# Order and sizes of the first loads, and the order of K and V in the first two blocks

**Profiler page.** One profiled execution on the slowest core, in us unless ns is written; L12 is line 12 of the kernel. 1 busy time (PEld: TensorE's weight loads), 2 busy tenths in 40 slices (PEclk: granted clock), 3 DMA queues, 4 the chain that ended last, 5 costly groups with the idle time before them and its releaser, 6 DMA issues.

```text
span 2086.9 us, 30398 instructions; the slowest of 8 cores (2077.2 to 2086.9 us)
## 1 busy us (share of the span) xinstructions
PE 2021.6 (97%) x11760; PEld 1043.6 (50%) x11760; DVE 566.4 (27%) x1334; ACT 488.4 (23%) x639; POOL 149.2 (7%) x364
## 2 busy tenths in 40 slices
PE   5999999999998999999999999999998999999997
PEld 2444466666665444444444444444444754444456
DVE  0111144445556412212212212122122530303033
ACT  0110088777785101001001001001002410000002
POOL 3000000000000000000000000000000000000001
PEclk9999999999999999999999999999999999999999
DMA  9885133333325355455455455455453743747359
GB/s 153 140 129 94 30 62 77 72 72 73 81 55 92 61 97 98 84 97 97 84 98 96 84 98 96 84 98 94 85 98 79 127 105 70 159 81 156 73 126 311
DMA packets 92812, 207.00 MB, mean 99 GB/s; under 512 B 11776, under 2 KB 51712, under 8 KB 87680
## 3 DMA queue, kind: packets, MB, share of 16 engines
q0 software_dynamic: 34816, 141.74, 39.3%
q1 hardware_dynamic: 57856, 63.32, 10.8%
HBM read 294.31 MB, written 24.12 MB: 153 GB/s over the span
## 4 chain that ended last, share of the span: by engine, by line
PE 88%; DMA 5%; DVE 2%; ACT 2%; issue 1%; POOL 1%; DVEq 0%; SPq 0%; ACTq 0%; POOLq 0%
PE PS L181 88%; DMA AR<-xkv 2%; ACT AR L437 2%; DMA AR<-scr_h 1%; DMA scr_h<-wmt 1%; POOL AR L219 1%; DMA AR<-WdownP 1%; DMA out<-AR 0%; DVE AR L484 0%; DVE AR L451 0%; DMA AR<-AR 0%; DVE AR L371 0%; DVE stat L882 0%; DVE stat L495 0%; DVE AR L528 0%
## 5 line engine op out<-in xcount | busy, mean ns | idle before, releaser
L181 PE MATMUL PS<-AR 128*128 128x512 bf16 (+4 forms) x11296 | 1979.0, 334 | 45.6 <-DMA AR<-WkT 21.0
L181 PEld LDWEIGHTS PS<-AR 128*128 128x128 bf16 x11296 | 1005.0, 98 | 994.5 <-issue 87.3
L437 ACT ACTIVATE AR<-PS,negc 128x1024 bf16<-128x1024 f32 (+7 forms) x384 | 322.8, 865 | 100.3 <-PE PS L181 91.1
L786 ACT ACTIVATE AR<-PS,sgate 128x512 bf16<-128x512 f32 x128 | 88.0, 687 | 825.5 <-PE PS L181 825.5
L790 DVE SCALAR_TENSOR_TENSOR AR<-PS,scombo,AR 128x512 bf16<-128x512 f32 x128 | 96.1, 751 | 445.4 <-ACT AR L786 445.4
L741 DVE CAST AR<-PS 128x512 bf16<-128x512 f32 x128 | 88.5, 692 | 276.0 <-PE PS L181 276.0
L635 POOL DMA_DIRECT2D AR<-WupT x64 | 33.8, 529 | 838.2 <-PE PS L181 838.2
L451 DVE TENSOR_TENSOR AR<-AR,maskb 128x128 bf16<-128x128 bf16 x256 | 52.3, 218 | 117.7 <-ACT AR L437 117.5
L891 DVE TENSOR_TENSOR a_b<-PS,AR 128x512 f32<-128x512 f32 (+1 forms) x16 | 9.7, 622 | 271.5 <-PE PS L181 267.8
L1000 ACT ACT_TABLE_LOAD x1 | 1.3, 1283 | 349.3 <-DVE mv L998 349.3
L276 DVE TENSOR_TENSOR AR<-PS,AR 128x512 bf16<-128x512 f32 x32 | 21.8, 690 | 221.0 <-PE PS L181 221.0
(11 more groups left out here) (72 smaller groups left out, 319.0 us busy)
## 6 DMA issues: line engine op xcount, KB each, us to landing
AR<-WupT POOLq DMA_DIRECT2D x64, 512.0 KB, 6.8
AR<-WgateT POOLq DMA_DIRECT2D x64, 512.0 KB, 11.0
AR<-WdownP POOLq DMA_DIRECT2D x32, 1024.0 KB, 10.2
AR<-AR SPq DMA_DIRECT2D x256, 64.0 KB, 4.9
AR<-xkv POOLq DMA_DIRECT2D x6, 2048.0 KB, 22.1
AR<-WqT POOLq DMA_DIRECT2D x16, 512.0 KB, 6.6
AR<-xtok SPq DMA_DIRECT2D x16, 512.0 KB, 4.3
scr_h<-AR SPq DMA_DIRECT2D x32, 256.0 KB, 2.3
```

Of the source, the lines that this page charges most:

```text
L181: return pe.matmul(o, lhsT, rhs, start=start, stop=stop, skip_group_check=True)
L437: et = p.inc(ac.activation(ebuf[:, :, cs:], sps[:, :, cs:], AF.Exp, bias=negc[:, 0:1], scale=INV_SQRT_D), "ac")
L786: at = p.inc(ac.activation(gsl[k], bank(2 + k), AF.Silu, bias=0.0, scale=sgate[:, c:c + 1]), "ac")
```

**Old kernel.**

| what | value |
|---|---|
| time, median of 3 runs | 2091.55 us (2090.55 to 2092.16) |
| the profiled execution | 2087.97 us; span of its slowest core 2086.9 us |
| spans of the 8 cores | 2077.2 to 2086.9 us |
| PE (TensorE matmul) busy | 2021.6 us, 97% of the span |
| share of PE in the chain that ended last | 88%; DMA 5% |
| PE idle for DMA of WkT | 21.0 us |
| median time from issue to landing: x0, Wk, Wv pieces of 256 KB | 22.1, 23.0, 24.3 us |
| the same: x1 pieces of 512 KB | 47.6 us |

**Reference program.**

```python
kg = jnp.einsum('bse,ged->bgsd', x, Wk) + bk[None, :, None, :]
vg = jnp.einsum('bse,ged->bgsd', x, Wv) + bv[None, :, None, :]
k = jnp.repeat(kg, per, axis=1)
v = jnp.repeat(vg, per, axis=1)
scores = jnp.einsum('bhqd,bhkd->bhqk', q, k) * (1.0 / np.sqrt(d))
```

**Patch.** The loads of x0 and Wk come in turn in five pieces each, of 2, 4, 4, 4 and 2 chunks kc; then x1 in the same five pieces; then Wv in four, of 2, 4, 5 and 5 chunks. K's bias has a semaphore of its own and is the first load on SyncE's queue; the other small constants wait there for the first piece of Wv. TensorE does K of block 0 and of block 1 piece by piece, in banks 0 to 3 and 4 to 7, then V of both blocks for each piece of Wv, in the same eight banks. The loads of blocks 3 and 4 are both issued when V of both blocks is done. Blocks from 2 on are as before.

```diff
-        for dst, src in [(bkc[:, :], bk_col), (bvr, bv_row), (bqc[:, :], bq_col),
+        consts = []
+        for dst, src in [(bvr, bv_row), (bqc[:, :], bq_col),
                          (suug[:, :], su_ug), (sudp[:, :], su_dp), (wsup[:, :], ws_up),
                          (wsgt[:, :], ws_gate)]:
-            cst = p.inc(sy.dma_start(dst, src[:, :]), "cst", 16)
+            consts.append((dst, src))
+        def piece(dst, src, part, name):
+            lo, hi = part[0] * 512, part[1] * 512
+            return p.inc(gp.dma_start(dst[:, lo:hi], src[:, lo:hi]), name, 16)
...
-        for q in range(8):
-            x0.append(piece(xs[0], xkv[0], q, 8, "x0"))
-            wkt.append(piece(wk_sb, WkT, q, 8, "wk"))
-            wvt.append(piece(wv_sb, WvT, q, 8, "wv"))
-        for q in range(4):
-            x1.append(piece(xs[1], xkv[1], q, 4, "x1"))
+        parts = [(0, 2), (2, 6), (6, 10), (10, 14), (14, 16)]
+        vparts = [(0, 2), (2, 6), (6, 11), (11, 16)]
+        for q, part in enumerate(parts):
+            x0.append(piece(xs[0], xkv[0], part, f"x0{q}"))
+            wkt.append(piece(wk_sb, WkT, part, f"wk{q}"))
+        for q, part in enumerate(parts):
+            x1.append(piece(xs[1], xkv[1], part, f"x1{q}"))
+        for q, part in enumerate(vparts):
+            wvt.append(piece(wv_sb, WvT, part, f"wv{q}"))
+        bk_tok = p.inc(sy.dma_start(bkc[:, :], bk_col[:, :]), "bkc", 16)
+        p.w(sy, wvt[0])
+        for dst, src in consts:
+            cst = p.inc(sy.dma_start(dst, src[:, :]), "cst", 16)
...
-            p.w(ac, cst, tok)
+            p.w(ac, bk_tok, tok)
...
-        for b in range(NBLK):
+        for b, toks in enumerate((x0, x1)):
+            for q, (lo, hi) in enumerate(parts):
+                p.w(pe, toks[q], wkt[q] if b == 0 else None)
+                for g in range(4):
+                    for kc in range(lo, hi):
+                        inst = k_mm(4 * b + g, g, xs[b], kc)
+                    if hi == KC:
+                        evac_k(4 * b + g, p.inc(inst, "pe"), g, b)
+        for q, (lo, hi) in enumerate(vparts):
+            p.w(pe, wvt[q])
+            for b in range(2):
+                for tt in range(4):
+                    bk = 4 * b + tt
+                    p.w(pe, free[bk])
+                    for kc in range(lo, hi):
+                        inst = v_mm(bk, tt, xs[b], kc)
+                    if hi == KC:
+                        ptok = p.inc(inst, "pe")
+                        evac_v(bk, ptok, b * 4 + tt)
+        x_load(3, ptok)
+        x_load(4, ptok)
+        for b in range(2, NBLK):
             x = xs[b % 3]
```

More of the change, by code:

```diff
@@ L133, in build_nc @@
         p = Prog(nc, stack)
-        p.sem("pe", "dv", "ac", "pl", "cst", "cw", "xq")
+        p.sem("pe", "dv", "ac", "pl", "cst", "bkc", "cw", "xq")
         p.sem(*[f"xk{i}" for i in range(3)], *[f"x0{i}" for i in range(8)],
-              *[f"x1{i}" for i in range(4)], *[f"wk{i}" for i in range(8)],
+              *[f"x1{i}" for i in range(5)], *[f"wk{i}" for i in range(8)],
               *[f"wv{i}" for i in range(8)], "wq0", "wq1",
@@ L287, in v_mm @@
                       wv_sb[:, kc * 512:(kc + 1) * 512], kc == 0, kc == KC - 1)
-        for b in range(NBLK):
-            x = xs[b % 3]
[L291 to L328, removed]
@@ new lines, in build_nc @@
+        x_load(3, ptok)
+        x_load(4, ptok)
+        for b in range(2, NBLK):
+            x = xs[b % 3]
+            p.w(pe, x_tok[b])
+            for g in range(4):
+                bk = kv_n[0] % 8
+                kv_n[0] += 1
+                p.w(pe, free[bk])
+                for kc in range(KC):
+                    inst = k_mm(bk, g, x, kc)
+                evac_k(bk, p.inc(inst, "pe"), g, b)
+            for tt in range(4):
+                bk = kv_n[0] % 8
+                kv_n[0] += 1
+                p.w(pe, free[bk])
+                for kc in range(KC):
+                    inst = v_mm(bk, tt, x, kc)
+                ptok = p.inc(inst, "pe")
+                evac_v(bk, ptok, b * 4 + tt)
```

**Forecast.** The start was bound by the last load gap's close plus PE work left: Wv at about 50 us and 128 matmuls end block 1 near 78, capped to 80 instead of 85.4; the rest follows, giving 2086.2 us, range 2081 to 2091.

**Effect.** Run time stayed within half a per cent, down by 0.42%.

The changed kernel takes 2082.74 us against 2091.5 us before, 8.8 us less: a ratio of 0.9958, 95% interval 0.9946 to 0.997. The span of the slowest core in the profiled run fell from 2086.9 to 2080.0 us. One of the five runs was disturbed (2397 us) and is left out of the ratio; the other four took 2080.62 to 2083.49 us.

The account below looks back on a forecast made before the run.

Parts of the forecast that it names:

- the order of K and V: Start, blocks 0 and 1: x0, Wk, x1 ahead of Wv, so 25 units instead of 26 come first; 128 matmuls left.
- the gain hangs on the pace of landing: First loads: at 1.98 us a unit, 1 us gained; at 1.75, Wv begins at about 50 us, block 1 ends near 78.
- the third x block caps the gain: Load behind 10.9 MB, moved at about 69 us; its slowest part perhaps at 76 to 79 us, limiting the gain.
- my 80 us for the end of block 1: End of block 1, allowing for the third x block: 80 us instead of 85.4.
- V of both blocks (128 matmuls) is what is left when Wv comes: Blocks 0 and 1: when Wv's first part lands, V of both remains, again 128 matmuls; 27.6 us before the change.
- 78 us before the cap: End of block 1 at 1.75 us a unit, with Wv beginning at about 50 us, before allowing for the third x block.
- The fear that they would hold up block 2: Strongest way to slower: constants beside x2 and Wv's late pieces delay blocks 1 and 2 to 91 us, about 2097 us total.
- the biases come long before they are needed: Evacuations of K and V: the biases arrive long before they are needed; no size given.
- all behind it is bound by TensorE and moves along: Everything after block 1: PE-bound, so it moves along with block 1's end, 80 us instead of 85.4.

**Why the prediction held, and where its sum was off.**

I forecast 2086.2 us, 5.3 us faster, in a range of 2081 to 2091; the kernel took 2082.74 us, 8.8 us faster. The direction and the place were right. Two terms of the sum were mis-sized, two were left out (TensorE's backlog when Wv comes, and the transfers at the very end), and the order of K and V, taken as part of the gain, adds nothing once the pieces are larger.

**The main cause is the pace at which the first loads land, and larger pieces alone are enough for it.** With nothing changed but x0, Wk and Wv cut into five pieces each instead of eight, the kernel took 2081.59 us, 0.9963 of the time before (0.9949 to 0.9976); the whole change gives 0.9958 (0.9946 to 0.997). The first piece of x1, behind the same 24 units of 256 KB, landed at 49.0 us instead of 57.5 on the median core, and block 1 ended at 77.6 instead of 86.1. With the whole change it ended at 77.3.

**That the gain hangs on the pace of landing: right.** The prediction said that at 1.98 us per unit of 256 KB the new order would bring 1 us (its own figures, 56 + 27.6, give 83.6 and not 84.4 us, so 1.8 us), and that larger pieces and the missing constants would bring the pace nearer to the 1.6 us that the bytes moved allow. It took 1.75 us per unit as the likely pace. On core 2, from the 2nd unit at 9.2 us to the 25th at 46.2, it was 1.61 us. This term was too cautious: Wv began to land at 46.2 us and not at 50. The bytes show the same. On core 7 in the kernel before, 9.0 MB had been moved when the 26th unit landed at 57.6 us (148 GB/s for 40 us, then 175 GB/s), where that unit and the constants need 7.2. With larger pieces alone, 7.6 MB had been moved at 49.1 us, and 7.2 were needed. The engines carried later loads while an early one was still incomplete; nearly all of this running ahead is gone.

The Trainium skill, "DMA: Bandwidth & Descriptors", section "Why a DMA increments its semaphore by 16 and not by 1", says that one DMA runs on up to 16 engines which finish independently, and that only the full count means that all of it has landed. The 1.8 MB moved too early agrees with that. The same page, section "Latency and other measured facts", calls two of the 16 engines usually slower on loads issued by GpSimd, with contention at the ports that serve the descriptor rings as a best guess; no run here shows single engines, so this stays open.

**That the third x block caps the gain: wrong.** It was taken to land at 76 to 79 us, since its last part would lag behind the mean of the engines. It landed at 70.6 to 72.4 us on the eight cores, before block 1 ended at 76.5 to 78.6. The lag that I carried over from the kernel before (there it landed at 79.0 us on core 7) went with the way the first loads were cut: with larger pieces alone the third block landed at 70.7 us on the median core, against 78.8. This term alone set my 80 us for the end of block 1, where core 2 shows 77.6.

**That V of both blocks (128 matmuls) is what is left when Wv comes: wrong as the limit.** On core 2 Wv's first piece landed at 46.2 us, about 3 us before TensorE had worked off K of both blocks. The last gap closed at 28.6 us, with 216 matmuls left, 46.7 us of work, and about 1.6 us more at a reduced clock (0.50 of full from 30 to 32 us). From there on TensorE is the limit, and a faster landing of Wv or x1 would bring nothing on that core. The prediction's sum left this backlog out. With the measured 46.2 us it would have given 46.2 + 27.6, or 73.8 us, for the end of block 1. That it named 78 us before the cap, near the measured 77.6, is partly luck: a pace taken too slow made up for the missing term.

**The new order does bring something, but only where pieces are small.** With the new order and the old 256 KB pieces (constants first) the kernel took 2086.02 us, 0.9977, and block 1 ended 4.1 us earlier than before. With larger pieces already there, order and late constants together moved it by 0.3 us (77.6 to 77.3), and the order with the constants still first ended block 1 at 78.9 us, 1.3 us later than the larger pieces in the old order. The two causes overlap: the new order also has fewer changes from tensor to tensor, since x1 and Wv come in a row, and either way TensorE ends up with about the same finish. The old order with larger pieces closes its last gap at 49 us with 128 matmuls left, the new one at 28.6 us with 216; both end near 77.

**Moving the constants is worth about 1.6 us at the end of block 1, and nothing that shows in the total.** With them back at the start, x0 and Wk were complete 1.8 us later and block 1 ended 1.6 us later; the total, 2082.97 us, can't be told from the changed kernel's. The fear that they would hold up block 2 from their new place did not come true: TensorE ran from 28.6 us on without a gap until block 4 was done. That the biases come long before they are needed was right for K's (2.9 us) and wrong for V's: on core 2 the last constant landed at 71.8 us, and the first evacuations of V began at 71.97 us, having waited for it. They cost TensorE nothing, since it needed the first of those banks again only at about 77 us.

**That all behind it is bound by TensorE and moves along: right up to the last matmul, not behind it.** The last matmul ended at 2067.6 to 2076.4 us on the eight cores before and at 2062.8 to 2065.9 us after, so the latest core gained 10.5 us, much as at the end of block 1 (89.3 to 78.6). But the slowest core's span fell by only 6.9 us. Behind the last matmul seven of the eight cores needed 8.8 to 9.6 us before, and the slowest, core 7, needed 12.1; after, four needed 9.4 to 10.4 us and the other four 12.5 to 14.9. The slowest core after, core 2, ends on a chain of transfers and not on TensorE: a store of the output and then a load of scratch that the second layernorm needs. The chain of core 2 after:

```profile
2042.87 13.89 DMA out<-AR
...
2058.85 13.48 DMA AR<-scr_h
```

The chain of core 7 before, where the same two took 9.66 and 12.50 us:

```profile
2048.64 9.66 DMA out<-AR
...
2059.34 12.50 DMA AR<-scr_h
```

The prediction put nothing at this. Why more cores end on these transfers after the change is not shown; the differences there, up to 6 us between cores, are larger than the 0.3 us between the end of block 1 with larger pieces alone and with the whole change.

What stays open is why small loads that alternate between tensors land late. With the old 256 KB pieces issued two at a time from each tensor, a unit landed every 1.58 us in the stretch with the pairs (9th to 21st unit), against 1.99 us with a change of tensor after each piece and 1.52 us in loads of 512 KB. So the change of tensor is the larger part there. Yet x1, behind the last unpaired pieces, began to land at 53.1 us, midway between 57.5 and 49.0, and that remainder has no explanation. That small loads are merely issued later is not the cause: the kernels part after the 9th unit, at about 23 us, when all of these loads had been issued. The profile gives no DMA engine by itself, so the mechanism is not shown.

**What to carry to other kernels.**

When TensorE waits for pieces at the start, compare the bytes moved by a landing with the bytes that had to come before it: a surplus (here 1.8 MB of 9.0) says that loads are completing late while later ones already move. Then issue fewer and larger pieces, with a small one only at either end, and change from tensor to tensor less often, before the work is reordered; five pieces instead of eight gave the whole gain here. For a change of order, count the matmuls left when the last gap closes: an earlier close with more left may be the same finish. And look at the end of the span too: a gain at the start can be lost in part behind the last matmul.

**What the runs showed of the hardware.**

Loads of the same total size, on the same queue and at nearly the same rate of bytes, landed at different times depending on how they were cut and in which sequence: unit 26 at 57.5 us (256 KB, tensor changed every time), 53.1 us (256 KB, two in a row) and 49.0 us (512 KB). The rate of bytes on core 7 was 148, 145 and 152 GB/s in the first 40 us. Between the 9th and the 21st unit one landed every 1.99, 1.58 and 1.52 us. Loads of 256 KB that all came from one tensor, in the kernel with the new order alone, landed every 1.58 us.
